# Second routing's order in the first, and the attention's first statistics, weights and clears taken out of its head

## The diff under test

In the first routing, VectorE, ScalarE and TensorE take the order that the second one has, with the shares of a group computed ahead of it. The attention's weights get buffers of their own for the whole kernel and are loaded by SyncE at the end of the first routing. The statistics and the root for the first sequence are computed at the end of the first experts. The attention's buffers are cleared after its first normalisation, and its pipeline has one step less at the start.

```diff
@@ route_and_shared, sync
+            if first_layer:
+                for dst, src in st.attention_loads:
+                    sp.dma_start(dst, src).then_inc(st.attention_set, 16)
             sp.wait_ge(experts_in, 16 * (1 + NG // 2))
@@ route_and_shared, vector, first layer
                 choose(0)
-                for g in range(NG - 1):
+                open_tiles(0)
+                take_logits(0)
+                shift_group(0)
+                normalise(1)
+                place_tiles(0)
+                share_group(0)
+                for g in range(NG):
+                    if g:
+                        gate(g - 1, 3)
+                    take_rows(g)
                     gate(g, 0)
+                    advance(g)
+                    if g + 2 < NG:
+                        normalise(g + 2)
                     if g:
                         add_shared(g - 1, 0)
-                    normalise(g + 1)
-                    open_tiles(g)
+                    if g + 1 < NG:
+                        choose(g + 1)
                     gate(g, 1)
-                    take_logits(g)
-                    shift_group(g)
                     if g:
                         add_shared(g - 1, 1)
-                    place_tiles(g)
-                    if g in (2, 4):
-                        moments(g // 2 + 1)
+                    if g + 1 < NG:
+                        open_tiles(g + 1)
+                        take_logits(g + 1)
+                        shift_group(g + 1)
                     gate(g, 2)
-                    share_group(g)
-                    take_rows(g)
-                    if g < NG - 2:
-                        gate(g, 3)
-                    advance(g)
-                    choose(g + 1)
-                g = NG - 1
...
+                    if g + 1 < NG:
+                        place_tiles(g + 1)
+                        share_group(g + 1)
+                    if g in (1, 3):
+                        moments(g // 2 + 2)
+                gate(NG - 1, 3)
@@ route_and_shared, scalar
                 silu(g, 0)
-                if late and g + 1 < NG:
+                if first_layer and g == 0:
+                    tangents(0)
+                if g + 1 < NG:
                     keep_xnT(g + 1, 0)
                     keep_xnT(g + 1, 1)
                     keep_logits(g + 1)
-                if first_layer and g == NG - 1:
-                    tangents(g)
                 silu(g, 1)
-                if first_layer and g < NG - 1:
-                    tangents(g)
+                if first_layer and g + 1 < NG:
+                    tangents(g + 1)
                 silu(g, 2)
...
@@ route_and_shared, tensor: the first layer's own order is gone, both layers run
             up(0, 0)
             count(0)
             base(0)
             planes(0)
             for g in range(NG):
                 if g:
                     up(g, 0)
                 if g + 1 < NG:
                     flip_x(g + 1, 0)
                     flip_x(g + 1, 1)
                 if g:
                     down(g - 1, 0)
                 if g + 1 < NG:
                     logits_of(g + 1)
                 up(g, 1)
...
@@ experts, first layer: gpsimd behind its last store, vector behind its last step
+                pool.memset(st.row_power[:, :], -0.5).then_inc(st.attention_set, 1)
+                pool.memset(st.row_eps[:, :], EPS).then_inc(st.attention_set, 1)
+                pool.wait_ge(st.norm_link, TB)
+                pool.wait_ge(st.attention_set, 16 * len(st.attention_loads) + 2)
+                pool.tensor_tensor(out=st.row_eps[:, :], in0=st.row_moments[:, :, 1], in1=st.row_eps[:, :],
+                                   op=ALU.add).then_inc(st.var_ready, 1)
+                pool.wait_ge(st.var_ready, 1)
+                pool.tensor_tensor(out=st.row_rstd[:, :], in0=st.row_eps[:, :], in1=st.row_power[:, :],
+                                   op=ALU.pow).then_inc(st.rstd_ready, 1)
...
+                for t in range(TB):
+                    v.wait_ge(st.got_rows[t], 16 * K)
+                    nc.vector.bn_stats(st.row_stats[:, t, :], st.x[:, t * D:(t + 1) * D]).then_inc(st.stats_done, 1)
+                v.wait_ge(st.stats_done, TB)
+                for t in range(TB):
+                    nc.vector.bn_aggr(st.row_moments[:, t, :], st.row_stats[:, t, :]).then_inc(st.norm_link, 1)
@@ attention
-        def steps(stage):
-
-            for s in range(-3, 2):
+        def steps(stage, between):
+
+            for s in range(-2, 2):
+                if s == -1:
+                    between()
                 stage(s, s % 2)
...
-            for i in range(2):
-                nc.vector.memset(val[i][:, :, :, :], 0.0).then_inc(cleared, 1)
...
+            def clear():
+                for i in range(2):
+                    nc.vector.memset(val[i][:, :, :, :], 0.0).then_inc(cleared, 1)
...
-            all_steps(v, stage)
+            all_steps(v, stage, clear)
...
-            for dst, src in loads:
-                act.dma_start(dst, src).then_inc(weights_in, 16)
-            act.wait_ge(cleared, 6 + 2 * HK)
...
-            all_steps(act, stage)
+            all_steps(act, stage, lambda: act.wait_ge(cleared, 6 + 2 * HK))
```

More of the change, by code:

```diff
@@ L550, in _ @@
                     keep_logits(g + 1)
-                if first_layer and g == NG - 1:
-                    tangents(g)
                 silu(g, 1)
-                if first_layer and g < NG - 1:
-                    tangents(g)
+                if first_layer and g + 1 < NG:
+                    tangents(g + 1)
                 silu(g, 2)
[L557 to L564, removed]
+                silu(g, 3)
             if late:
@@ L648, in _ @@
             logits_of(0)
-            if first_layer:
-                for g in range(NG - 1):
-                    up(g, 0)
[L652 to L662, removed]
+            up(0, 0)
+            count(0)
+            base(0)
+            planes(0)
+            for g in range(NG):
+                if g:
+                    up(g, 0)
+                if g + 1 < NG:
                     flip_x(g + 1, 0)
                     flip_x(g + 1, 1)
+                if g:
+                    down(g - 1, 0)
+                if g + 1 < NG:
                     logits_of(g + 1)
[L666 to L669, removed]
                 up(g, 1)
[L671 to L674, removed]
+                if g:
+                    down(g - 1, 1)
+                if g + 1 < NG:
+                    count(g + 1)
                 up(g, 2)
+                if g + 1 < NG:
+                    base(g + 1)
                 up(g, 3)
[L677 to L702, removed]
+                if g + 1 < NG:
+                    planes(g + 1)
             down(NG - 1, 0)
@@ L1157, in attention @@
         X = st.x
[L1158 to L1167, removed]
+        wqkv, wo, ident_b, cos_t, sin_t = st.wqkv, st.wo, st.ident_b, st.cos, st.sin
+        weights_in, weights = st.attention_set, 16 * len(st.attention_loads) + 2
+        stats, moments, rstd = st.row_stats, st.row_moments, st.row_rstd
         out_moments = m.sb(n + "out_moments", [P, 2 * TB, 2])
         power = m.sb(n + "power", [P, TB])
-        rstd = m.sb(n + "rstd", [P, TB])
         out_st = m.sb(n + "out_st", [P, 2 * TB, 6])
@@ L1204, in attention @@
         got = st.got_rows
[L1205 to L1208, removed]
+        stats_done, norm_link, var_ready, rstd_ready = st.stats_done, st.norm_link, st.var_ready, st.rstd_ready
         xn_ready = m.sem(n + "xn_ready")
@@ L1256, in last_steps, with all_steps @@
                 stage(s, s % 2)
-        def all_steps(eng, stage):
-            steps(stage)
+        def all_steps(eng, stage, between=lambda: None):
+            steps(stage, between)
             with eng.Fori(0, (B - 4) // 2) as i:
@@ L1295, in root @@
             def root(b):
-                if there(b):
+                if there(b) and b:
                     pool.wait_ge(norm_link, 2 * b + 2)
@@ L1352, in _ @@
         def _(v):
-            for i in range(2):
-                nc.vector.memset(val[i][:, :, :, :], 0.0).then_inc(cleared, 1)
[L1355 to L1360, removed]
+            def clear():
+                for i in range(2):
+                    nc.vector.memset(val[i][:, :, :, :], 0.0).then_inc(cleared, 1)
+                    nc.vector.memset(parts[i][:, :, :, :], 0.0).then_inc(cleared, 1)
+                v.wait_ge(cleared, 4)
+                for i in range(2):
+                    for u in range(HK):
+                        nc.vector.memset(parts[i][:, NH + u:NQK:HK, MS, u * MP:(u + 1) * MP], -1.0).then_inc(cleared, 1)
+                    nc.vector.memset(val[i][:, :, :, HD:HD + 1], 1.0).then_inc(cleared, 1)
             def maximum(b, k):
@@ L1400, in row_stats @@
             def row_stats(b):
-                if there(b):
+                if there(b) and not (isinstance(b, int) and b == 0):
                     for j in range(TB):
@@ L1445, in turn @@
```

(19 more changed lines are left out.)

## The program it belongs to

```python
# x: (16, 256, 256); E = 64 experts, F = 64 wide, K = 4 per token; 2 shared experts, 256 wide
def ffn(x):
    logits = x @ router_w
    topk_idx = top_k(logits + router_bias, 4)
    share = softmax(logits)[topk_idx]; share /= share.sum()
    routed = sum over the 4 experts: share * ((silu(x @ wg[e]) * (x @ wu[e])) @ wd[e])
    shared = sum over 2: (silu(x @ swg[s]) * (x @ swu[s])) @ swd[s]
    return routed + shared
x = x + 0.5 * ffn(layernorm(x))
x = x + attention(layernorm(x))   # 16 heads of 16, 8 key heads, rotary, softmax, output projection;
                                  # 256 tokens give 2 blocks of 128, all selected; masked entries are -10000
x = x + 0.5 * ffn(layernorm(x))
```

## Baseline

| what | value |
|---|---|
| time, median of 3 runs | 1435.56 us (1433.5 to 1439.75) |
| profiled execution, its own time | 1432.81 us |
| its span in the trace | 1431.0 us |
| mean granted TensorE clock | 0.958 of full speed |
| TensorE matmul busy | 1244.9 us (87%) |
| VectorE busy | 935.9 us (65%) |
| ScalarE busy | 695.0 us (49%) |
| GpSimd busy | 869.6 us (61%) |
| bytes moved by DMA | 250.53 MB, mean 175 GB/s |

### Its profile

The page is one execution under the profiler, slowest core; times in us unless marked ns, Lnnn a source line. Parts: engine busy times, 40 slices in busy tenths (PEclk is TensorE's granted clock), DMA queues, the critical chain, the costliest instruction groups (busy, mean ns, idle before and its releaser), DMA issues. The chain is left out here.

```text
span 1431.0 us, 27528 instructions
## 1 busy us (share of the span) xinstructions
PE 1244.9 (87%) x7586; PEld 800.6 (56%) x7587; DVE 935.9 (65%) x3185; ACT 695.0 (49%) x1359; POOL 869.6 (61%) x950
## 2 busy tenths in 40 slices
PE   4999988699989757999999999689999989988882
PEld 2555555577767524454555554346656567666661
DVE  4887875345544458989898988367767443346665
ACT  1111110356656438888888888411111155555551
POOL 1466566444677538788778851036666647777773
PEclk9999989799999969999999999879999999999996
DMA  9993223689999803333232310033233378899997
GB/s 366 395 402 142 96 94 112 203 271 298 286 292 302 249 21 44 49 41 48 40 47 41 45 21 1 15 143 116 88 120 109 109 220 272 260 292 356 377 357 261
DMA packets 123973, 250.53 MB, mean 175 GB/s; under 512 B 23168, under 2 KB 72960, under 8 KB 122496
## 3 DMA queue, kind: packets, MB, share of 16 engines
q0 software_dynamic: 55296, 127.71, 30.3%
q1 hardware_dynamic: 61088, 104.89, 21.9%
q10 hardware_dynamic: 7520, 17.14, 3.5%
HBM read 134.58 MB, written 115.08 MB: 174 GB/s over the span
## 5 line engine op out<-in xcount | busy, mean ns | idle before, releaser
L255 POOL DMA_INDIRECT sorted_x<-r_xn,rows x256 | 261.3, 1021 | 190.4 <-DVE rows L355 104.5
L844 POOL DMA_INDIRECT results<-e_y,e_dest x192 | 187.7, 977 | 75.5 <-issue 45.9
L882 PE MATMUL e_p_u<-up,e_xT 128*128 x1536 | 208.9, 280 | 7.5 <-ACT e_hT L938 6.8
L882 PEld LDWEIGHTS e_p_u<-up,e_xT 128*128 128x128 f32 x1536 | 190.1, 195 | 12.7 <-issue 12.1
L1329 POOL DMA_INDIRECT x_res<-results,rows x104 | 166.4, 1600 | 25.8 <-issue 24.0
L1366 DVE TENSOR_REDUCE a_mx<-a_p_s 128x2 f32<-128x512 f32 x256 | 169.8, 681 | 16.4 <-PE a_p_s L1627 16.3
L945 ACT ACTIVATE e_y<-e_p_y 128x512 f32<-128x512 f32 x192 | 114.6, 598 | 130.0 <-DMA results<-e_y,e_dest 72.5
L874 PE MATMUL e_p_x<-ident,e_xt 128*128 128x128 f32 x768 | 128.0, 290 | 49.9 <-DMA e_xt<-sorted_x 45.7
L530 ACT ACTIVATE r_hT<-r_p_g 128x512 f32<-128x512 f32 x64 | 38.2, 597 | 264.7 <-PE r_p_u L576 264.7
L1528 ACT ACTIVATE a_prob<-a_p_e 128x512 f32<-128x512 f32 x256 | 146.7, 605 | 18.5 <-PE a_p_e L1638 16.9
L874 PEld LDWEIGHTS e_p_x<-ident,e_xt 128*128 128x128 f32 x768 | 82.4, 143 | 115.6 <-DMA e_xt<-sorted_x 67.2
(11 more groups left out here) (195 smaller groups left out, 2240.5 us busy)
## 6 DMA issues: line engine op xcount, KB each, us to landing
sorted_x<-r_scratch SPq DMA_DIRECT2D x48, 528.0 KB, 16.4
e_xt<-sorted_x POOLq DMA_DIRECT2D x96, 264.0 KB, 4.7
e_xt<-sorted_x SPq DMA_DIRECT2D x96, 264.0 KB
e_dn<-in_dn SPq DMA_DIRECT2D x384, 64.0 KB
results<-e_y POOLq DMA_DIRECT2D x96, 256.0 KB, 4.0
yk<-results ACTq DMA_DIRECT2D x28, 512.0 KB, 5.9
up<-in_up SPq DMA_DIRECT2D x2, 4096.0 KB, 21.2
up<-in_up SPq DMA_DIRECT2D x8, 1024.0 KB, 5.3
```

The source lines that it names most:

```text
L255: pool.indirect_dma_start(io.sorted_x[:, :], bass.IndirectOffsetOnAxis(ap=st.rows[:, k, t:t + 1], axis=0), xn[:, t, :], None).then_inc(sca ...
L844: pool.indirect_dma_start(io.results[:, :], bass.IndirectOffsetOnAxis(ap=dest[:, i:i + 1], axis=0), y[p % 4][:, j, :], None).then_inc(y_ou ...
L882: last = nc.tensor.matmul(p_u[b][:, j * P:(j + 1) * P], xT[b][:, j, c, :], st.up[:, ds(at[j] + c * 2 * F, 2 * F)], start=(c == 0), stop=(c ...
```

## Forecast, written ahead of the run

TensorE was taken to bound the routing stages. Routing 9 us plus attention's head 6.5 minus weight loads 0.5 gave 15 us, so 1435.6 us became 1421 us, range 1412 to 1430 us.

## Measured

Run time went down by 1.1%.

The kernel after took 1419.64 us (median of 4 runs, 1415.1 to 1421.39), the kernel before 1434.53 us in the same comparison. The ratio is 0.9888, with a 95% interval of 0.9865 to 0.9912: 12.6 to 19.4 us less, 1.1%. The profiled execution took 1420.54 us, with a span of 1418.7 us and a mean granted clock of 0.958, as before.

What follows compares the result with a forecast made beforehand.

Steps and rivals of the forecast that it cites:

- The tail goes under the last matmuls: End of first routing: GpSimd's late last scatters, part of the 19.2 us, get hidden by making rows at each group's start.
- The second routing as a measurement of the order: First routing: the second routing's 214.7 us against 233.9 measures the new order, a difference of 19.2 us before corrections.
- its two corrections: First routing: 5 us for a longer opening and 5 us for new TensorE waits inside groups, leaving 9 us gain.
- The strongest rival: First routing: VectorE too full, transposes wait 3.5 us in eight groups, 28 us instead of 5; about 1443 us; slower: 0.05.
- TensorE's chain: First routing: the part of the 19.2 us difference besides the scatter tail; the prediction gave it no size.
- The attention's head: Attention's start: without buffers, statistics and root before normalisation, the chain to the first scores moves up by 6.5 us.
- The weight loads: End of first routing: loading under 1 MB of attention weights on lightly used DMA queues costs at most 0.5 us.
- The sum, 15 us: Whole kernel: 9 us from the routing plus 6.5 from the head minus 0.5 for the loads gives 15 us.

## Afterwards

### Why the prediction was right, and which of its terms were mis-sized

The prediction said 1421 us (1412 to 1430); measured were 1419.64 and, in another comparison, 1415.73 us. The main cause is the first routing's order, which alone took the kernel from 1433.36 to 1419.65 us. In the trace the order made the stage 14.4 us shorter: about 9 us of that were a tail of scatters behind the last matmuls, and 5 us were TensorE's own chain.

**The tail goes under the last matmuls: right.** GpSimd writes each group's rows into the sorted table by 16 scatters, and the first experts wait for the last of them. Before, the last group's rows were computed inside that group, its scatters started at 232.28 and ended after TensorE and VectorE had finished, and the experts waited. With those 16 scatters left out of the kernel before, the first expert load came at 248.52 instead of 257.54 us. In the kernel after, the rows are computed one group ahead, their scatters start at 217.53, and the last one starts at 239.48, 2.1 us ahead of VectorE's last addition. The margin is small: before, the first expert load followed the last scatter by 3.30 us, and after it follows by 3.64. By an estimate from these rows, an end of TensorE and VectorE that came 0.4 us earlier would leave the scatters last again.

What sets the length of such a batch is GpSimd's rate: from its second scatter on one starts every 1.26 us, the second starts 4.25 us after the first, and so the last of the 16 starts 22 us after the first (232.28 to 254.24 before, 217.53 to 239.48 after). Each lands 2.4 us (median) after its issue. The Trainium skill, DMA: Bandwidth & Descriptors, section "Anatomy of one DMA — SWDGE (gpsimd) path", gives 2.0 us plus the bytes over 436e3 for one transfer that GpSimd issues; for the 135 KB of one scatter (128 rows of 1056 bytes) that is an estimate of 2.3 us. By that fit, this trace agrees (2.4 us in the kernel before, 2.5 after).

**The second routing as a measurement of the order, and its two corrections: the corrections were the mis-sized terms.** The prediction took the second routing, which already had the new order, as a measurement of it. That stage took 214.7 us from its first shared matmul to the first expert load, the first routing 233.9 us. The prediction added 5 us for a longer opening and 5 us for new waits inside the groups, and came to a gain of 9 us. With the new order the first routing took 219.3 us (243.12 - 23.84), 4.6 us over the second routing and not 10; the gain was 14.4. The opening, from the first `up` to the second, took 19.9 us (43.74 - 23.84) against 16.1 in the second routing (952.17 - 936.09): 3.8, not 5. Inside the groups TensorE waited for VectorE's work on the row numbers twice, behind the two places where VectorE also computes the moments. The timeline of the kernel after has these two, and the two longest waits of its opening:

```profile
34.44 0.39 PE L628 MATMUL r_p_r<-unit_p,r_scratch 64*128 64x256 bf16 x1 [3.38 <-DVE r_scratch L337]
...
37.65 1.94 PE L589 MATMUL r_p_t<-ident,r_xn 128*128 128x128 f32 x8 [2.81 <-DVE r_scratch L346]
...
87.51 1.07 PE L589 MATMUL r_p_t<-ident,r_xn 128*128 128x128 f32 x8 [1.39 <-DVE r_scratch L346]
...
139.24 0.96 PE L589 MATMUL r_p_t<-ident,r_xn 128*128 128x128 f32 x7 [1.39 <-DVE r_scratch L346]
```

Those two waits (87.51 and 139.24) are 2.8 us, not 5. With the 3.8 us of the opening they make 6.6, and the stage is 4.6 us longer than the second routing: the rest of it ran 2.0 us shorter, which was not traced. The strongest rival, a wait of 3.5 us in each of the eight groups, needed VectorE to be full; behind the opening the only such waits were those two of 1.39 us.

**TensorE's chain, which the prediction only had as part of a difference.** The prediction named the tail as one part of the difference between the two routings and did not say what the rest was. The new order costs in the opening and pays in the groups behind it. Up to group 1's first `up` the old order took 22.2 us (45.91 - 23.67), the new one 33.5 (57.34 - 23.84). From there to the end of the last `up`, read from the start of the load that waits for it (237.06 and 231.90), the old order took 191.2 us and the new one 174.6: 16.6 us less, for 11.3 us more before, which leaves 5 us. Timeline of before, group 1's first `up`, a wait as every group had it, and the wait in group 6:

```profile
45.91 1.94 PE L576 MATMUL r_p_g<-up,sup 128*128 128x512 f32 x4
...
97.73 2.00 PE L608 MATMUL r_p_r<-rw,up 128*128 128x64 f32 x16 [0.74 <-ACT up L522]
...
202.76 1.94 PE L597 MATMUL r_p_t<-ident,r_xn 128*128 128x128 f32 x8 [3.93 <-DVE r_scratch L343]
205.38 3.67 PE L608 MATMUL r_p_r<-rw,up 128*128 128x64 f32 x16 [0.69 <-ACT up L522]
208.85 3.71 PE L576 MATMUL r_p_g<-up,sup 128*128 128x512 f32 x4
```

The old order put transposes, their copy on ScalarE and the logits directly behind one another, with 0.7 us of waiting for the copy each time; the new order has a `down` between them, and behind the opening the wait is gone. In group 6, where the old order has one `up` less ahead of the transposes than in the groups before it, these waited 3.93 us for VectorE's work on the row numbers (3.92 to 3.94 in all five profiles with the old order), and then the logits' matmuls took 3.67 us where they take 2.00 and the next `up` 3.71 us where it takes 1.94. The windows view shows the clock there, first of the kernel before, then of the kernel after (columns as above):

```profile
202.00:216.00 14.00, 12.56 (x37) 8.21 (x38) 10.10 (x41) 2.18 (x4) 7.09 (x7) 0.63 0.17 60
```

```profile
202.00:216.00 14.00, 14.00 (x48) 7.04 (x47) 11.07 (x27) 1.89 (x4) 8.92 (x9) 1.00 0.25 91
```

The granted clock averaged 0.63 of full speed over those 14 us, a mix of 1.2 and 2.4 GHz, behind a wait of 3.93 us, and stayed at 1.00 in the kernel after, which has no such wait there. The Trainium skill, TensorE: Matmul & The Clock Gate, part 1, says that these are the gate's two levels and that idleness brings the lower one; this trace agrees. By an estimate from the lines above, the lower clock added 0.9 us to the transposes (1.94 against 1.06), 1.7 to the logits and 1.8 to the `up`, so that the wait of 3.93 us cost about 8 in all. No run took this wait out alone.

**The attention's head, forecast 6.5 us: right.** The prediction expected the normalisation, and with it the chain to the first scores, to move up by 6.5 us once buffers, statistics and root were out of its way, with the clears hidden under the transposes and the first projection. In five profiles with the old head (three of the kernel before, one with the routing's order alone, one without the last scatters) it took 29.3, 27.0, 27.9, 27.7 and 27.2 us from the stage's start to the first scores, 27.8 on average; in three with the new head (two of the kernel after, one with the attention's part alone) 21.2, 20.4 and 20.7, 20.8 on average. That is 7.0 us. The normalisation moved by 6.6 us, from 6.85 us behind the stage's start (504.14 - 497.29) to 0.24 (483.23 - 482.99). The clears were hidden: they ended before VectorE began to wait for the first projection. So was the root: from GpSimd's last store of the first experts to the attention's first instruction there were 2.6 us before and 2.5 us after.

The 29.3 us of the first profile are an outlier. In it the second projection ran at half the clock (granted 0.50) in 3.75 us; in the four other profiles with the old head it ran at 1.00 in 1.95 or 1.96 us, as with the new head. The timeline has it so, first in the first profile of the kernel before, then in the third:

```profile
512.29 3.75 PE L1684 MATMUL a_p_q<-wqkv,a_xT 128*128 128x512 f32 x4 [1.65 <-ACT a_v_raw L1541]
```

```profile
505.77 1.95 PE L1684 MATMUL a_p_q<-wqkv,a_xT 128*128 128x512 f32 x4 [1.65 <-ACT a_v_raw L1541]
```

Both follow the same wait of 1.65 us, so the shorter projection is not the change's doing, and of the 8.0 us that two single profiles showed, 1.8 are this draw of the clock. Without that profile the old head is 27.4 us long and the gain 6.6 us.

In whole executions the head's part alone was worth only 1.9 to 6.7 us (1430.52 against 1433.36 us), and on top of the new order 3.9 us between medians (1415.73 against 1419.65 us). Where the rest went is open. By the means of three profiles before and two after, the first experts were 1.6 us longer after the change (237.5 and 239.2 us) and the second 2.6 us (284.8 and 287.4), which would account for it; but both stages vary by more than that between executions of one kernel.

**The weight loads, at most 0.5 us: not told apart.** Loading the attention's weights at the end of the first routing was to slow what runs beside it by at most 0.5 us. The first experts lasted 239.75 and 239.87 us in the first profiles of before and after, and 234.1 to 241.8 over all eight profiles of this case; a cost of half a us cannot be seen in that.

**The sum, 15 us: near the measured one partly by luck.** The terms that can be read in the stages add up to 14.3 us for the routing (means of three profiles before and two after) and 7.0 for the head, 21 us, of which 14.9 and 17.6 were measured in two comparisons. The routing was taken 5 us too low, mostly because both additions to it were too high (3.8 and 2.8 us where 5 and 5 were taken), and 3 to 6 us did not arrive at the end. The two errors nearly cancel. The time of the kernel was forecast well; the size of its largest term was not.

### What to carry to other kernels

Where a kernel has two stages of one kind in two orders, the better one is a measurement for the other: take its length and add only what the other stage has to do besides, with each wait sized from the room that the engine in question has in one period. Where a stage ends on a queue that takes a long batch for each piece (here 22 us of scatters), what counts is when the last batch may start, not how busy the queue is. And before a difference between two profiles in an untouched stage is explained, the same kernel is profiled again: one profile on each side would have told here that the change costs 8.7 us in the second experts.

### What the runs showed of the hardware

The second experts, a stage with a DMA share of 0.89 or 0.90, lasted 280.2 to 288.9 us over eight profiles with the same instructions for that stage; in the kernel before alone it was 280.2, 286.1 and 288.3. In the kernel before, the first 120 us of the stage ran alike; the difference lies behind them, where loads of results (`yk`, 512 KB each) join the other transfers. Windows of 60 us, 160 us into the stage, of the kernel before in its first profile and in its second:

```profile
1310.79:1370.79 60.00, 51.23 (x383) 38.53 (x381) 38.86 (x183) 35.85 (x93) 45.67 (x48) 1.00 1.04 375
```

```profile
1309.95:1369.95 60.00, 51.61 (x358) 39.24 (x357) 34.88 (x166) 34.26 (x84) 41.89 (x43) 0.92 0.95 329
```

The same program moved 375 GB/s in one execution and 329 in the other, and got through 48 and 43 scatters. TensorE's granted clock differed too, 1.00 and 0.92. Whether slower transfers made TensorE wait and so lowered its clock, or the other way round, is not shown, and what sets which of them an execution gets was not tried.
